# Expert weights of a mixture-of-experts stage in two buffers instead of four

## The edit

The four sets of weight buffers become two. Only experts 0 and 1 are loaded ahead. The transfer of expert e waits for the second fall of expert e-1 (`down` 4e-5); GpSimd splits the first half when the rises of expert e-2 are done (`h_mm` 4e-4), the second when its falls are (`down` 4e-4). The loops of SyncE, GpSimd, ScalarE and TensorE turn once for two experts instead of four.

```diff
--- before.py
+++ after.py
@@ -25,7 +25,6 @@
 VC = 6
 LN_EPS = 1e-5
 LAG = 3
-NW = 4
 PW = 256
 P0 = 4 * F0 // 2 + 5
 
@@ -119,7 +118,7 @@
         G = SM[:, 32:64].rearrange("p (b e) -> p b e", b=B)
         LNG, LNB = SM[:, 64:65], SM[:, 65:66]
 
-        WRAW = [fa(6144 + 514 * i, 514) for i in range(NW)]
+        WRAW = [fa(6144 + 514 * i, 514) for i in range(2)]
         HG = [fa(2048 + 1024 * i, 1024) for i in range(4)]
         CB = [fa(10240 + 2048 * i, 2048) for i in range(2)]
         CT = FA[0:E, 14336:14336 + T]
@@ -132,8 +131,8 @@
         EB2 = FA[0:E, 9348:9348 + 128]
         HHI = [ra(1024 * i, 1024) for i in range(2)]
         HLO = [ra(2048 + 1024 * i, 1024) for i in range(2)]
-        WHI = [ra(4096 + 1024 * i, 512) for i in range(NW)]
-        WLO = [ra(4608 + 1024 * i, 512) for i in range(NW)]
+        WHI = [ra(4096 + 1024 * i, 512) for i in range(2)]
+        WLO = [ra(4608 + 1024 * i, 512) for i in range(2)]
         V8 = [SM[:, 184 + 8 * j:192 + 8 * j] for j in range(4)]
         RS16 = SM[:, 80:96]
         MX16 = SM[:, 96:112]
@@ -165,7 +164,7 @@
             ffn_out logit_mm router dist inv_sum shares pair comb comb_t comb_s comb_bc comb_b comb_out
             wsplit1 wsplit2 h_mm gelu scaled hh hl down final out_done""".split()
         s = {k: sem(k) for k in names}
-        wld = [sem(f"ld_expert{i}") for i in range(NW)]
+        wld = [sem(f"ld_expert{i}") for i in range(2)]
         cbd = [sem(f"ld_comb{i}") for i in range(2)]
         block = ctx.enter_context(nc.Block())
 
@@ -235,9 +234,6 @@
                     .then_inc(cbd[i], 16)
             weights(0, 0)
             weights(1, 1)
-            sp.wait_ge(s["res0"], B)
-            weights(2, 2)
-            weights(3, 3)
 
             sp.wait_ge(s["comb_s"], 4)
             sp.dma_start(comb_dram, CT).then_inc(s["comb_out"], 16)
@@ -245,19 +241,17 @@
 
             shares(1, 1)
 
-            def ahead(e, j):
-
-                sp.wait_ge(s["down"], 4 * e - 4)
-                weights(e + 2, j)
-                sp.wait_ge(s["scaled"], 4 * e - 4)
-                shares(e, j % 2)
-
-            with sp.Fori(0, E // 4 - 1) as four:
-                for j in range(4):
-                    ahead(4 * four + 2 + j, j)
-            for e in (E - 2, E - 1):
-                sp.wait_ge(s["scaled"], 4 * e - 4)
-                shares(e, e % 2)
+            def expert(e, i):
+
+
+                sp.wait_ge(s["down"], 4 * e - 5)
+                weights(e, i)
+                sp.wait_ge(s["scaled"], 4 * (e - 1))
+                shares(e, i)
+
+            with sp.Fori(1, E // 2) as pair:
+                expert(2 * pair, 0)
+                expert(2 * pair + 1, 1)
             for half in range(2):
                 sp.wait_ge(s["final"], 2 * half + 2)
                 sp.dma_start(out[:, T // 2 * half:T // 2 * (half + 1)], HT[:, T // 2 * half:T // 2 * (half + 1)])\
@@ -330,16 +324,17 @@
                 nc.gpsimd.tensor_tensor(WLO[i][:, c], WRAW[i][:, c], WHI[i][:, c].bitcast(F32), ALU.subtract)\
                     .then_inc(s["wsplit2" if w else "wsplit1"], 1)
 
-            for e in range(NW):
+            for e in range(2):
                 pool.wait_ge(wld[e], 16)
                 split_weights(e, e, 0)
                 split_weights(e, e, 1)
-            with pool.Fori(1, E // NW) as four:
-                for i in range(NW):
-                    e = NW * four + i
-                    pool.wait_ge(wld[i], 4 * (e - i) + 16)
-                    pool.wait_ge(s["down"], 4 * e - 12)
+            with pool.Fori(1, E // 2) as pair:
+                for i in range(2):
+                    e = 2 * pair + i
+                    pool.wait_ge(wld[i], 8 * (e - i) + 16)
+                    pool.wait_ge(s["h_mm"], 4 * e - 4)
                     split_weights(e, i, 0)
+                    pool.wait_ge(s["down"], 4 * e - 4)
                     split_weights(e, i, 1)
 
 
@@ -549,11 +544,10 @@
                     g = A(HG[k % 4], bank(4 + 2 * (k % 2), 2), ACT.Gelu, bias=WRAW[i][:, 512 + k // 2:513 + k // 2])
                     g.then_inc(s["gelu"], 1)
                     hi_part(m - 1, k + 3)
-            for e in range(1, NW):
-                expert(e, e)
-            with act.Fori(1, E // NW) as four:
-                for i in range(NW):
-                    expert(NW * four + i, i)
+            expert(1, 1)
+            with act.Fori(1, E // 2) as pair:
+                expert(2 * pair, 0)
+                expert(2 * pair + 1, 1)
             hi_part(4 * E - 1, 3)
 
 
@@ -1227,7 +1221,7 @@
                     if k == LAG:
                         pe.wait_ge(s["wsplit2"], e + 1)
                     rise(4 * e + k, k, i)
-                    fall(4 * e + k - LAG, (k - LAG) % 4, i if k >= LAG else (i - 1) % NW)
+                    fall(4 * e + k - LAG, (k - LAG) % 4, i if k >= LAG else 1 - i)
             pe.wait_ge(s["x_lo"], 4 * NC)
             pe.wait_ge(s["wsplit1"], 1)
             pe.wait_ge(s["router"], NC)
@@ -1251,13 +1245,12 @@
             pe.wait_ge(s["wsplit2"], 1)
             fall(0, 0, 0)
             pe.wait_ge(s["comb_b"], NC)
-            for e in range(1, NW):
-                expert(e, e)
-            with pe.Fori(1, E // NW) as four:
-                for i in range(NW):
-                    expert(NW * four + i, i)
+            expert(1, 1)
+            with pe.Fori(1, E // 2) as pair:
+                expert(2 * pair, 0)
+                expert(2 * pair + 1, 1)
             for m in range(4 * E - LAG, 4 * E):
-                fall(m, m % 4, NW - 1, last=m >= 4 * E - 2)
+                fall(m, m % 4, 1, last=m >= 4 * E - 2)
 
 
 def kernel(**inputs):
```

## The computation

```python
logits = x @ router_w + router_b
probs = jax.nn.softmax(logits, axis=-1)
top_w, top_idx = jax.lax.top_k(probs, K)          # K = 42 of E = 64
top_w = jax.nn.softmax(top_w, axis=-1)
comb = jnp.zeros((N, E), x.dtype).at[jnp.arange(N)[:, None], top_idx].set(top_w)
h = jax.nn.gelu(jnp.einsum('td,edh->teh', xt, w1) + b1, approximate=False)
y = jnp.einsum('teh,ehd->ted', h, w2) + b2        # h is 256 wide
out = jnp.einsum('ted,te->td', y, comb)
```

## The kernel as it stood

| | |
|---|---|
| median of 3 runs | 1457.15 us (1449.98 to 1459.92) |
| the profiled execution | 1457.15 us |
| its span in the trace | 1455.4 us |
| TensorE matmul busy | 1382.5 us (95%) |
| VectorE busy | 1247.0 us (86%) |
| ScalarE busy | 1033.8 us (71%) |
| GpSimd busy | 593.5 us (41%) |
| weight transfer, issue to landing, median | 2.7 us |
| shares transfer, issue to landing, median | 4.7 us |

### Profiler output for the unedited kernel

The page is one execution under the profiler, slowest core; times in us unless marked ns, Lnnn a source line. Parts: engine busy times, 40 slices in busy tenths (PEclk is TensorE's granted clock), DMA queues, the critical chain, the costliest instruction groups (busy, mean ns, idle before and its releaser), DMA issues.

```text
span 1455.4 us, 21864 instructions
## 1 busy us (share of the span) xinstructions
PE 1382.5 (95%) x6710; PEld 1122.1 (77%) x6710; DVE 1247.0 (86%) x1900; ACT 1033.8 (71%) x1688; POOL 593.5 (41%) x501
## 2 busy tenths in 40 slices
PE   5899999977899999999689999999999999999998
PEld 4788888756688888887667888888888888888886
DVE  5788888677588888887889999999999999999998
ACT  6677777555377767766667777777777777777776
POOL 0333333234333333332414554555445545544550
PEclk9999999988899999999699999999999999999999
DMA  6100000000000000000023322332332233223331
GB/s 242 30 2 0 0 0 0 0 18 1 15 1 1 0 0 0 0 0 0 1 80 127 127 108 108 135 118 108 110 142 109 108 121 131 108 108 134 118 137 58
DMA packets 21678, 94.79 MB, mean 65 GB/s; under 512 B 2960, under 2 KB 3472, under 8 KB 13200
## 3 DMA queue, kind: packets, MB, share of 16 engines
q1 hardware_dynamic: 21648, 94.42, 17.6%
HBM read 92.83 MB, written 1.57 MB: 65 GB/s over the span
## 4 chain that ended last, share of the span: by engine, by line
PE 89%; DVE 8%; ACT 1%; DMA 1%; issue 1%; POOL 0%; DVEq 0%; SPq 0%; ACTq 0%
PE banks L174 22%; PE banks L175 22%; PE banks L176 22%; PE banks L1038 6%; PE banks L1061 4%; PE banks L1063 4%; PE banks L1057 3%; DVE arena_f L791 3%; PE banks L958 1%; PE banks L965 1%; PE banks L973 1%; DVE arena_f L864 1%; PE banks L1059 1%; DMA arena_f<-comb 0%; DVE small L860 0%
## 5 line engine op out<-in xcount | busy, mean ns | idle before, releaser
L896 DVE TENSOR_TENSOR arena_f<-arena_f 128x1024 f32<-128x1024 f32 x256 | 351.0, 1371 | 30.0 <-DMA arena_f<-comb 14.6
L892 DVE TENSOR_TENSOR arena_f32r<-arena_f,arena_f32r 128x1024 fp32r<-128x1024 f32 x256 | 346.9, 1355 | 10.8 <-ACT arena_f32r L534 10.2
L174 PE MATMUL banks<-arena_f32r 128*128 128x512 f32 (+3 forms) x860 | 343.2, 399 | 6.4 <-DVE arena_f32r L892 3.3
L549 ACT ACTIVATE arena_f<-banks,arena_f 128x1024 f32<-128x1024 f32 x252 | 281.9, 1119 | 81.3 <-PE banks L176 81.1
L175 PE MATMUL banks<-arena_f32r 128*128 128x512 f32 (+3 forms) x860 | 330.3, 384 | 0.0
L176 PE MATMUL banks<-arena_f32r 128*128 128x512 f32 (+3 forms) x860 | 327.4, 381 | 0.0
L534 ACT ACTIVATE arena_f32r<-arena_f 128x1024 fp32r<-128x1024 f32 x256 | 271.6, 1061 | 74.5 <-PE banks L176 72.0
L327 POOL TENSOR_TENSOR arena_f32r<-arena_f,constants 128x256 fp32r<-128x256 f32 x128 | 170.0, 1328 | 347.4 <-DMA arena_f<-in_ew 332.5
L285 POOL TENSOR_TENSOR arena_f<-arena_f,small 128x512 f32<-128x512 f32 (+2 forms) x192 | 175.1, 934 | 324.4 <-DVE small L710 324.4
L174 PE MATMUL banks<-normed_hi,arena_f32r 128*128 128x512 f32 (+1 forms) x598 | 242.8, 406 | 17.4 <-DVE arena_f32r L810 9.8
L176 PE MATMUL banks<-normed_hi,arena_f32r 128*128 128x512 f32 (+1 forms) x598 | 239.8, 401 | 0.0
(11 more groups left out here) (178 smaller groups left out, 1709.8 us busy)
## 6 DMA issues: line engine op xcount, KB each, us to landing
arena_f<-comb SPq DMA_DIRECT2D x63, 1024.0 KB, 4.7
arena_f<-in_ew SPq DMA_DIRECT2D x64, 257.0 KB, 2.7
arena_f<-in_ffn SPq DMA_DIRECT2D x1, 4630.5 KB, 21.7
arena_f<-in_a SPq DMA_DIRECT2D x1, 2048.0 KB, 10.8
arena_f<-in_tok SPq DMA_DIRECT2D x1, 1024.0 KB, 4.6
arena_f<-in_a SPq DMA_DIRECT2D x1, 1024.0 KB, 7.7
out<-residual SPq DMA_DIRECT2D x2, 512.0 KB, 2.7
comb<-arena_f SPq DMA_DIRECT2D x1, 512.0 KB, 4.2
```

The source lines that it names most:

```text
L174: pe.matmul(o, w_hi, x_hi, start=start, stop=False, **kw)
L549: g = A(HG[k % 4], bank(4 + 2 * (k % 2), 2), ACT.Gelu, bias=WRAW[i][:, 512 + k // 2:513 + k // 2])
L892: V.tensor_tensor(HLO[k % 2], HG[k % 4], HHI[k % 2].bitcast(F32), ALU.subtract).then_inc(s["hl"], 1)
L896: V.tensor_tensor(HG[k % 4], HG[k % 4], CB[i][:, 1024 * (k % 2):1024 * (k % 2) + 1024], ALU.mult)\
```

## A guess before measuring

The prediction took TensorE to set the pace over the expert stage, with late weights adding 62 x 0.83 = 51 us to the kernel before. It forecast 1508 us, with a range of 1488 to 1530 us.

## On the chip

Slower: a run takes 3.3% more time than it did.

The kernel with two buffers takes 1505.43 us (median of 4 runs, 1501.33 to 1507.62); the kernel before took 1458.54 us (median of 4) in the runs beside it. The ratio is 1.0333, with a 95% interval of 1.0287 to 1.0379: slower by 46.9 us. The profiled execution has a span of 1506.2 us against 1455.4.

What follows compares the result with a forecast made beforehand.

Steps and rivals of the forecast that it cites:

- TensorE sets the pace: Expert stage: TensorE busy for all 100.00 of 100 us, four chunks of 2.78 us, 11.12 us an expert.
- the second fall's end: Expert e-1 on TensorE: matmuls issued by T+5.56 and ended 0.16 us later, T being that expert's start.
- the transfer's issue: Weight request of expert e: issued 0.18 us after the second fall of expert e-1 ends.
- GpSimd's first operation: Split of the first half: GpSimd's first multiply starts 2.84 us after the transfer is issued.
- the two operations that split a half: GpSimd's multiply and subtract on the first half: 2.95 us, ending at T+11.69.
- the release of TensorE and its first weight load: Start of an expert after the split: some 0.2 to 0.3 us on top, giving T+11.9 to T+12.0.
- the sum: Late start of TensorE against T+11.12: 0.83 us for each of experts 2 to 63, 51 us in all.
- the second half of the weights: Second half's load and split: wanted only 8.34 us into the expert, so it hides.
- nothing is won back: Next request hangs on a fall of the delayed expert, so none of the 0.8 us an expert is recovered.
- earlier shares: Shares come 2.8 us earlier and end short VectorE waits that TensorE never felt: no gain.
- that rival: GpSimd's split shrinks from 2.95 to about 2.2 us, time stays about 1460 us; chance of within 1%: 0.06.

## Afterwards

### Why the prediction was right, and where its terms were off

The main cause of the measured outcome: the weights of an expert are requested so late that the transfer and GpSimd's split of the first half end after TensorE has finished the expert before. TensorE starts each expert 0.75 us late (11.87 us an expert instead of 11.12), and 62 of them make 46.3 of the 46.9 us between the medians, 1505.43 against 1458.54. With only the request moved ahead, to the moment when the last gelu has read the buffer, the kernel with two buffers took 1459.49 us, 0.9976 of the time before in the runs beside it. With four buffers and only the request moved back to the late place it took 1503.06 us, 1.0276 of it. It is the time of the request, not the number of buffers.

Step by step:

- The prediction said that TensorE sets the pace and had no slack to give: four chunks of 2.78 us, 11.12 us an expert. That held in all variants in which the weights came in time.
- It put the second fall's end 5.72 us after the expert's start. It was 5.84: the first matmul after a pause is followed 0.33 us later by the next, not 0.23, which the count from a gapless stretch could not see.
- It took 0.18 us from there to the transfer's issue, 2.84 to GpSimd's first operation and 2.95 for the two operations that split a half. In one expert it was 0.15, 2.92 and 2.88 us, in the next 2.78 for the two operations, as their subtract took 1.59 and 1.50 us in turn.
- It estimated 0.2 to 0.3 us for the release of TensorE and its first weight load. This was the term that was too large: the matmul started 0.12 us after the subtract's end, and the weight load and the matmul began together, at 1211.97 and 1211.98. The Trainium skill, "TensorE: Matmul & The Clock Gate", section "Architectural detail: the array is 16× 32×32, not 1× 128×128", says that a matmul can begin before its weight load is complete. The trace agrees, with 0.01 us between the two starts of loads that take 0.19.
- So the sum was 0.83 us an expert and 0.75 was measured, 51 us against 46. The release was about 0.13 us too long, and the slower start of TensorE after a pause, 0.12 us by the second fall's end, was left out. That these two errors cancel is luck. What is left is mostly GpSimd's: 2.95 us against 2.88 and 2.78 in turn, which makes the distances of 11.91 and 11.82 us.
- It said that the second half of the weights is wanted only 8.34 us into the expert and hides. That held: in the expert that began at 1211.98 it was split at 1215.08, after 3.1 us.
- It said that nothing is won back, as the next request hangs on a delayed fall. That held: the distances stay 11.82 and 11.91 us through the whole stage. With the request moved 1.39 us later still, an expert took 13.24 us in 46 of 61 cases, 1.37 more, so the delay was passed on in full; in the other 15 a lower clock of TensorE came on top, as told at the end.
- It named as a rival that GpSimd's two operations would shrink to about 2.2 us once VectorE idles more. They stayed at 2.8 to 2.9 us. VectorE was still busy for 90.33 of 100 us, and the half is split just when it works.
- It said that earlier shares would help VectorE and not the kernel. VectorE's waits for them, 12.0 us between 800 and 1440 us before the change, are gone from the list of waits between 800 and 1480 us, and the kernel is slower all the same.

What that rival counted on, a faster GpSimd beside an idle VectorE, exists, but elsewhere: with the request 1.39 us later, GpSimd's last subtract of an expert took 0.73 us beside an idle VectorE, against 1.58 for the same operation three microseconds earlier beside a busy one. The Trainium skill, "SBUF — State Buffer", section "🔬 SBUF: two separate sides", tells of a pair of ports that VectorE and GpSimd share and lock for a whole instruction. The two durations agree with that, though no run here isolates the port.

### What to carry to other kernels

In this kernel the number of buffers didn't set the cost, the lead of the request did. Count from the event that lets the transfer be issued, through landing and every preparation, to the first use, and compare it with the time that the consumer spends until then. Here the way from the end of the second fall through transfer and split to the next expert's first matmul took 6.1 us, and TensorE had work for 5.4; its slow restart after the pause cost 0.1 more. When buffers are few, let the request wait for the true last reader of the buffer it overwrites (the raw weights were free 5.8 us before the event that was waited for), as the raw copy and the prepared copy come free at different times. A chain that was late by 0.7 us cost about that once per expert, and one that was ready 0.9 us early cost nothing. With a chain late by 2.1 us, an expert took 2.5 us longer on average, as the clock fell now and then.

### What the runs showed of the hardware

A pause of TensorE of under two microseconds can cost almost its own length again. With about 0.5 us of idle time before each expert (two buffers, the request after the second fall) the granted clock stayed at 1.00 in every 100 us window of the stage, and after the first expert the distances never left 11.81 to 11.92 us. With idle times of 1.8 to 1.9 us (the request 1.39 us later) the granted clock fell to 0.50, the 1.2 GHz level, after 15 of 61 pauses, and each fall cost 1.57 us: those experts took 14.81 us instead of 13.24. The other 46 pauses of the same length cost nothing further. From the first fall on, every third or fourth expert is a long one. In the one looked at closely the clock was still 1.00 at the end of the pause and fell within 0.7 us after TensorE had restarted. The Trainium skill, "TensorE: Matmul & The Clock Gate", section "What's actually happening", says that the clock is gated to half or full rate by how busy TensorE has been of late. The trace agrees on the two levels, 0.50 and 1.00. What sets the 15 pauses apart from the 46 stays open.
